# An attention front of a fused transformer kernel: text loads on another queue, roots, squares and sums in another order, small steps merged

## The chip, the cores and the metric

The kernel runs as one program on one core of a Trainium2 chip. The metric is the device time of one execution in microseconds; lower is better. The engines are called PE (TensorE), DVE (VectorE), ACT (ScalarE), POOL (GpSimd) and SP (SyncE, which here only issues transfers).

## What is computed

Sixteen images and sixteen texts go through one block. Three stages follow each other (cut to what matters here):

```python
h = einsum('bnk,ek->bne', patches16x16(x), W) + b        # 196 image tokens of 64
h = concatenate([h, txt], axis=1)                        # 708 tokens a sample
z = (h - mean) / sqrt(var + 1e-5)                        # over the 64 columns
q, k, v = split(z @ W_qkv + b_qkv)
q, k = q - mean(q), k - mean(k)
k2 = k*k / (sum(k*k) + 1e-7);  k2 = k2 / max(l2 norm over the tokens, 1e-12)
q2 = q*q / (sum(q*q) + 1e-7);  q2 = q2 / max(l2 norm over the columns, 1e-12)
h = h + (v + q2 @ (k2.T @ v) / sqrt(708)) @ W_out + b_out
h = h + ffn(layernorm(h))    # 4 heads x 4 experts of causal attention, gates, two layers
```

## The kernel before

The program has two parts. The **front** makes the tokens, the layer norm and the first attention (all lines up to the one that quotes `q2`). The **main part** is the `ffn` line, one sample after another, and begins on every engine with a wait for the semaphore `h2_done` at 8, which POOL raises once for each pair of samples. The change touches only the front.

The front works on pairs of samples (eight pairs, `PAIR = 2`, both samples side by side in 128 columns) and on six tiles of 128 tokens. A loop over `step` from -2 to 8 is written out once per engine, and every engine runs its instructions in the order of that text. In one step four pairs are in work: pair `tk = step + 2` has its patches multiplied, pair `nx = step + 1` is normalised, pair `mid = step` gets its keys and queries, pair `back = step - 1` gets its result. Every hand-over is a semaphore named after what was made.

What one step does, with the lines of the profile:

- PE: turns the normalised tokens (L1155, `xnt_psum`), two sums over the tokens of `back` (L1167 `KK`, L1170 `GT`), keys of `mid` (L1181), its value path (L1185, `vo_psum`), the small product `kvw_psum` of `back` (L1190), turns the squared keys (L1194, `k2t_psum`), queries (L1197), patches of `tk` (L1121, here called the token product), the result of `back` (L1207, `t2_psum`), turns the image tokens of `tk` (L1129 and L1130), fourth powers of the queries (L1215, `q4s_psum`).
- ACT: a root for the queries' lengths (L608), copies `XNT` (L612), squares the centred tokens (L616, `SQ`), copies out two parts of bank 6 (L620 `KKS`, L624 `GTB`), the root of the variance (L628), the root of the keys' length (L632), squares of keys (L637, `K2T`) and queries (L640, L643), the image tokens' bias and copies to `H` (L647 `TOKT`, L650, L651).
- DVE: sum, mean and centring of `nx` (L823, L825, L828), the keys' length (L832, L834), variance, epsilon and reciprocal (L837, L839, L842), the keys' scale (L847, L849), the value path added to `H` (L853), `KV1` and its scaled blocks `KVW` (L857, L864), the keys' normalisation (L868 to L875), and for the queries of `back` six small steps (L878 to L890), then `TMP` (L895).
- POOL: `XN` = centred tokens by the reciprocal root (L469), bias onto `H` (L472), `TMP` onto `H` (L478, which raises `h2_done`).

In the ACT text the root of the variance and the root of the keys' length stand ahead of `K2T`:

```python
act.wait_ge(S("var_rec"), nx + 1)          # L626
act.activation(RSTD, RVAR, ACT.Sqrt).then_inc(S("rstd"), 1)
act.wait_ge(S("k_len2"), back + 1)
act.activation(SN[:, 1:2], SN[:, 0:1], ACT.Sqrt).then_inc(S("k_len"), 1)
act.wait_ge(S("k_psum"), mid + 1)
act.activation(K2T[:, :], two_banks(2), ACT.Square, bias=BKQ[:, 0:1]).then_inc(S("k2t"), 1)
```

Ahead of the loop SP issues the weights `W1S` and the images `X` of all eight pairs (L403, L405). ACT issues the identity, the weights `W2S` and `W3S`, and the texts of all eight pairs in two pieces each (L591, L592), all of it ahead of its first arithmetic. Transfers issued by SP and by ACT are two queues of the same 16 DMA engines. The one-time `main_weights` on DVE (L798 to L814) stand in step -1 behind the variance's reciprocal.

## Time and profile before

| what | value |
|---|---|
| median of 3 runs (lowest to highest) | 1688.28 us (1685.89 to 1688.89) |
| the profiled execution, its own time | 1688.36 us |
| its span, first to last instruction | 1686.6 us |
| PE, DVE, ACT, POOL busy over the span | 85%, 78%, 55%, 42% |
| last `h2_done`, end of the front | 176.8 us after the span's start |

The span is one execution as the hardware profiler saw it; the 1.8 us between span and time lie around the first and last instruction. The busy shares are means over two parts that have little in common, so they tell nothing of the front, which is about a tenth of the time. Matmul ends are modelled, and a busy PE may run at either of its clock's two levels.

### The profile page before, as it was taken

To read this page: it belongs to the slowest core of one execution; us is meant where nothing else is said; L and a number is where in the kernel's file an instruction comes from. 1 tells how busy PE (TensorE), PEld (TensorE's weight loads), DVE (VectorE), ACT (ScalarE), POOL (GpSimd) and SP (SyncE) were. 2 spreads that over 40 slices of the span, in tenths; PEclk is the share of its full clock that TensorE was granted. 3 is DMA by queue.
4 is the path that set the end of the run, shared out by engine and by line. 5 is a ranking of instruction groups with operands and counts; after the bars stand their busy time and mean duration, and the time that the engine had idled before them with its cause. 6 is when DMAs were issued, how large, how long until landed. Compare 5 with 4: busy or idle time off the path is not lost.

```text
span 1686.6 us, 33054 instructions
## 1 busy us (share of the span) xinstructions
PE 1439.7 (85%) x12474; PEld 823.1 (49%) x12474; DVE 1310.8 (78%) x2680; ACT 932.2 (55%) x2023; POOL 716.4 (42%) x837
## 2 busy tenths in 40 slices
PE   3898378998989898989898989898989899989862
PEld 2777234454545454545454545454545454545331
DVE  1676488788888888888888898989898989887432
ACT  1433115766656565656566656666666666565740
POOL 1322532345444444444445454545454535442432
PEclk7899579999999999999999999999999999999985
DMA  8000235222323232323232222222222322230000
GB/s 316 1 1 1 30 49 62 34 39 34 43 35 43 34 43 34 43 34 43 35 42 34 37 32 38 33 37 34 36 32 36 41 35 43 35 43 2 7 5 4
DMA packets 59638, 65.83 MB, mean 39 GB/s; under 512 B 20312, under 2 KB 58200, under 8 KB 58456
## 3 DMA queue, kind: packets, MB, share of 16 engines
q1 hardware_dynamic: 55792, 60.25, 24.7%
q10 hardware_dynamic: 3688, 3.48, 0.7%
q8 instruction: 99, 1.62, 0.4%
q14 instruction: 59, 0.48, 0.1%
HBM read 13.31 MB, written 2.90 MB: 10 GB/s over the span
## 4 chain that ended last, share of the span: by engine, by line
PE 49%; DVE 31%; ACT 7%; issue 5%; POOL 5%; ACTq 2%; DMA 0%; SPq 0%; POOLq 0%; DVEq 0%
PE PS L1287 12%; DVE NM L913 11%; PE PS L1249 9%; PE PS L1264 8%; PE PS L1299 4%; POOL S L564 4%; ACT PT L667 4%; PE PS L1317 2%; DVE NP L913 2%; PE PS L1394 2%; PE PS L1267 2%; DVE OT L942 2%; DVE Y L1060 2%; PE PS L1399 1%; DVE YC L963 1%
## 5 line engine op out<-in xcount | busy, mean ns | idle before, releaser
L667 ACT ACTIVATE PT<-PS 128x392 f32<-128x392 f32 (+3 forms) x1408 | 690.1, 522 | 283.1 <-PE PS L1249 277.7
L913 DVE TENSOR_REDUCE NM<-PS 128x1 f32<-128x452 f32 (+4 forms) x1216 | 689.5, 586 | 162.1 <-PE PS L1264 105.7
L1264 PE MATMUL PS<-KA,QA 125*128 125x452 bf16 (+5 forms) x2048 | 490.7, 292 | 58.1 <-DVE NM L913 27.9
L1249 PE MATMUL PS<-QA,KA 128*128 128x392 bf16 (+3 forms) x1408 | 484.2, 346 | 64.6 <-ACT PT L667 57.6
L502 POOL TENSOR_SCALAR_AFFINE_SELECT PT<-PT 128x512 f32<-128x512 f32 (+1 forms) x384 | 249.0, 658 | 373.9 <-ACT PT L667 372.4
L1287 PE MATMUL PS<-PT,VA 128*32 128x196 f32 (+4 forms) x5120 | 306.0, 366 | 0.4 <-POOL PT L502 0.4
L1264 PEld LDWEIGHTS PS<-KA,QA 125*128 125x128 bf16 (+1 forms) x2048 | 181.5, 100 | 203.4 <-DVE NM L913 93.2
L1249 PEld LDWEIGHTS PS<-QA,KA 128*128 128x128 bf16 (+1 forms) x1408 | 143.8, 103 | 251.0 <-ACT PT L667 163.2
L1267 PE MATMUL PS<-MASKB,IDB 128*128 128x128 bf16 (+3 forms) x896 | 226.6, 253 | 0.0
L1287 PEld LDWEIGHTS PS<-PT,VA 128*32 128x32 f32 x5120 | 137.6, 109 | 151.5 <-issue 124.6
L564 POOL TENSOR_TENSOR S<-S,NEG_HALF 128x24 f32<-128x24 f32 x32 | 137.0, 4282 | 2.7
L913 DVE TENSOR_REDUCE NP<-PS 128x2 f32<-128x392 f32 (+1 forms) x192 | 113.3, 599 | 28.3 <-PE PS L1267 28.1
L1299 PEld LDWEIGHTS PS<-W3S,OT 128*128 128x128 f32 x768 | 102.5, 191 | 27.9 <-ACT NT L681 11.8
L1299 PE MATMUL PS<-W3S,OT 128*128 128x84 f32 x768 | 104.8, 273 | 8.2 <-ACT NT L681 4.7
L1267 PEld LDWEIGHTS PS<-MASKB,IDB 128*128 128x128 bf16 (+1 forms) x896 | 89.5, 100 | 31.0 <-issue 0.2
L716 ACT COPY QR<-PS 128x354 f32<-128x354 f32 x96 | 43.6, 454 | 62.9 <-PE PS L1370 62.9
L942 DVE TENSOR_TENSOR OT<-PS,MT 128x708 f32<-128x708 f32 x64 | 56.8, 888 | 14.8 <-PE PS L1287 12.3
L536 POOL TENSOR_TENSOR Q<-QR,Q 128x354 bf16<-128x354 f32 x64 | 63.4, 991 | 5.3
L561 POOL TENSOR_SCALAR S<-S 128x24 f32<-128x24 f32 x32 | 6.8, 212 | 136.4 <-DVE S L960 136.4
L534 POOL TENSOR_SCALAR Q<-QR 128x354 bf16<-128x354 f32 x64 | 39.2, 613 | 51.2 <-DVE QR L1019 49.0
L553 POOL TENSOR_TENSOR MIXP<-RAW,S 128x384 f32<-128x384 f32 x64 | 52.5, 896 | 7.7 <-DVE S L1057 6.6
L1370 PE MATMUL PS<-XFT,WQ 128*128 128x354 f32 x128 | 52.7, 495 | 2.2 <-ACT QR L716 2.2
(202 smaller groups left out, 1624.6 us busy)
## 6 DMA issues: line engine op xcount, KB each, us to landing
QA<-Q SPq DMA_DIRECT2D x192, 177.0 KB, 6.4
X<-in_x SPq DMA_DIRECT2D x8, 1176.0 KB, 17.1
KA<-K SPq DMA_DIRECT2D x128, 44.2 KB, 6.8
KA<-K2B SPq DMA_DIRECT2D x64, 44.2 KB, 7.0
MT<-MK SPq DMA_DIRECT2D x64, 44.2 KB, 4.4
out<-OUT SPq DMA_DIRECT2D x16, 160.0 KB
H<-in_txt ACTq DMA_DIRECT2D x8, 256.0 KB, 14.1
QA<-NT SPq DMA_DIRECT2D x32, 33.2 KB
```

What stands on the lines that cost most here:

```text
L502: pool.affine_select(out=PT[j][0:r, :, 0:r], in_=PT[j][0:r, :, 0:r], pattern=[[0, EXPERTS], [1, r]], compare_op=ALU.is_ge, fill=0.0, base= ...
L536: pool.tensor_tensor(low, src, mid, ALU.subtract).then_inc(S("q3"), 1)
L564: pool.tensor_tensor(S1[:, v + 1, :], S1[:, v, :], NEG_HALF, ALU.pow).then_inc(S(f"{name}_rstd"), 1)
L667: act.activation(PT[j][0:r, e0:e0 + ne, lo - j * P:lo - j * P + w], PS[0:r, ring_bank(S_BANKS, p, slot), 0:ne * w].rearrange("p (e w) -> p ...
L913: dve.tensor_reduce(dst, PS[0:r, ring_bank(M_BANKS, 1 - p, slot), 0:ne * w].rearrange("p (e w) -> p e w", e=ne), AX.X, ALU.max, negate=Tru ...
L942: stage(dve.tensor_tensor(OT[:, 0:SEQ], PS[:, PV_BANK:PV_BANK + 2, :].rearrange("p a w -> p (a w)")[:, 0:SEQ], MT[q][:, n, :], ALU.mult), ...
L1249: pe.matmul(PS[0:r, ring_bank(S_BANKS, p, slot), 0:ne * w], KA[p][:, n, j * P:j * P + r], QA[p][:, h0:h0 + ne, lo:lo + w], start=True, sto ...
L1264: mm = pe.matmul(bank[:, e * w:(e + 1) * w], QA[q][0:P - MROWS, n * EXPERTS + e0 + e, s0:s0 + r], KA[q][0:P - MROWS, n, lo:lo + w], start= ...
L1267: mm = pe.matmul(bank.rearrange("p (e w) -> p e w", e=ne)[:, :, w - r:w], IDB[:, 0:r], MASKB[:, 0:r].rearrange("p (e w) -> p e w", e=1).br ...
L1287: mm = pe.matmul(PS[32 * e:32 * e + 32, PV_BANK + bank, at:at + hi - lo], VA[q][0:r, j, n, :], PT[j][0:r, e, lo - j * P:hi - j * P], start ...
L1299: mm = pe.matmul(side(TILES * SELC)[:, t * SELC:(t + 1) * SELC], OT[:, t * P:(t + 1) * P], SEL[:, n, :], start=True, stop=True)
L1370: pe.matmul(side(hi - lo), w, XFT[p][:, lo:hi], start=True, stop=True).then_inc(S("proj"), 1)
```

## The change

Texts are issued by SP, each pair's two pieces behind that pair's images. On ACT `K2T` stands ahead of the two roots; the root of the variance takes epsilon and the division by 64 in (bias and scale) and the reciprocal follows on DVE; the scaled blocks `KVW` move from DVE to ACT, behind the root of the keys' length and ahead of the queries' square; `KKS` shrinks to one column. On DVE the mean is folded into the centring, the variance comes ahead of the keys' length and waits for the squares directly, `KKD` is read from PSUM behind both `GTB` copies, the reciprocal of the root comes behind `main_weights`, and the queries' six small steps become three. Two sums (`k2s`, `q2s`) stay in PSUM. On PE the small product `kvw_psum` comes behind the turned keys and waits also for `kk`. `XC` and `SQ` are kept sample by sample instead of tile by tile, so `XN` is read and written in pieces of 64.

```diff
@@ SP
             for i in range(PAIRS):
                 sp.dma_start(X[:, i, :, :, :], a["x"][i, :, :, :, :]).then_inc(S(f"x_in{i}"), 16)
+                b = slice(i * PAIR, (i + 1) * PAIR)
+                sp.dma_start(H[:, b, 2:TILES, :], a["txt"][:, b, 2:TILES, :]).then_inc(S(f"txt_in{i}"), 16)
+                sp.dma_start(H[IMG_TAIL:P, b, 1, :], a["txt"][IMG_TAIL:P, b, 1, :]).then_inc(S(f"txt_in{i}"), 16)
@@ POOL
-                    pool.tensor_tensor(XN[:, nx % 2, :, :].rearrange("p t (b e) -> p t b e", b=PAIR), XC[:, :, :, :], per_token(RSTD),
+                    pool.tensor_tensor(XN[:, nx % 2, :, :].rearrange("p t (b e) -> p b t e", b=PAIR),
+                                       XC[:, :, :].rearrange("p (b t) e -> p b t e", b=PAIR), per_batch(RSTD),
                                        ALU.mult).then_inc(S("xn"), 1)
@@ ACT
-            txt(0)
-            txt(1)
             act.dma_start(W3S[:, :], a["w3"]).then_inc(S("w3_in"), 16)
-            for i in range(2, PAIRS):
-                txt(i)
...
-                    act.copy(KKS[:, :], PS[:, 6, KK_AT:KK_AT + P + 1]).then_inc(S("kks"), 1)
+                    act.copy(KKS[:, :], PS[:, 6, KK_AT + P:KK_AT + P + 1]).then_inc(S("kks"), 1)
...
-                if 0 <= nx < PAIRS:
-                    act.wait_ge(S("var_rec"), nx + 1)
-                    at_least(act, "xn", nx)
-                    act.activation(RSTD, RVAR, ACT.Sqrt).then_inc(S("rstd"), 1)
-                if BACK:
-                    act.wait_ge(S("k_len2"), back + 1)
-                    at_least(act, "k_scale", back)
-                    act.activation(SN[:, 1:2], SN[:, 0:1], ACT.Sqrt).then_inc(S("k_len"), 1)
                 if MID:
                     act.wait_ge(S("k_psum"), mid + 1)
...
                     act.activation(K2T[:, :], two_banks(2), ACT.Square, bias=BKQ[:, 0:1]).then_inc(S("k2t"), 1)
+                if 0 <= nx < PAIRS:
+                    act.wait_ge(S("var"), nx + 1)
...
+                    act.activation(STD, VAR, ACT.Sqrt, bias=EPS[:, 0:1], scale=1.0 / E).then_inc(S("std"), 1)
+                if BACK:
+                    act.wait_ge(S("k_len2"), back + 1)
...
+                    act.activation(SN[:, 1:2], SN[:, 0:1], ACT.Sqrt, scale=float(SEQ)).then_inc(S("k_len"), 1)
+                    act.wait_ge(S("kv1"), back + 1)
+                    act.wait_ge(S("k_scale"), back + 1)
...
+                        act.activation(KVW[eb, eb], KV1[eb, :], ACT.Copy, scale=SN[eb, 3:4]).then_inc(S("kvw"), 1)
@@ DVE
-                    stage(dve.tensor_scalar(MEAN, MEAN, 1.0 / E, None, ALU.mult), "mean")
-                    dve.wait_ge(S("mean"), nx + 1)
                     at_least(dve, "xn", nx)
-                    stage(dve.tensor_tensor(XC[:, :, :, :], pair(nx), per_token(MEAN), ALU.subtract), "centred")
+                    stage(dve.scalar_tensor_tensor(XC[:, :, :], SUM.rearrange("p (k o) -> p k o", o=1).broadcast_to((P, TB, E)), -1.0 / E,
+                                                   pair_rows(nx), ALU.mult, ALU.add), "centred")
+                    dve.wait_ge(S("squared"), nx + 1)
...
+                    stage(dve.reduce_sum(VAR, SQ[:, :, :], AX.X), "var")
...
+                    dve.wait_ge(S("gt"), 2 * (back + 1))
...
+                    stage(dve.tensor_tensor(KKD[:, :], PS[:, 6, KK_AT:KK_AT + P], IDENT, ALU.mult), "kk")
...
+                    dve.wait_ge(S("std"), nx + 1)
+                    stage(dve.reciprocal(RSTD, STD), "rstd")
...
-                        stage(dve.tensor_scalar(KVW[eb, eb], KV1[eb, :], SN[eb, 3:4], None, ALU.mult), "kvw")
...
-                    stage(dve.tensor_scalar(NQ2, NQ2, NORM_EPS, None, ALU.max), "nq_max")
...
+                    stage(dve.tensor_tensor(QLEN, q2s, NQ, ALU.max), "nq")
                     dve.wait_ge(S("nq"), back + 1)
...
+                    stage(dve.reciprocal(FQ, QLEN), "fq")
@@ PE
-                if BACK:
-                    pe.wait_ge(S("kks"), back + 1)
-                    pe.wait_ge(S("gt"), 2 * (back + 1))
-                    pe.matmul(PS[:, 6, KVW_AT:KVW_AT + E], GTB[:, :], VOW[:, :], start=True, stop=True).then_inc(S("kvw_psum"), 1)
                 if MID:
                     pe.wait_ge(S("k2t"), mid + 1)
...
                     mm.then_inc(S("k2t_psum"), 1)
+                if BACK:
+                    pe.wait_ge(S("kks"), back + 1)
+                    pe.wait_ge(S("gt"), 2 * (back + 1))
+                    pe.wait_ge(S("kk"), back + 1)
+                    pe.matmul(PS[:, 6, KVW_AT:KVW_AT + E], GTB[:, :], VOW[:, :], start=True, stop=True).then_inc(S("kvw_psum"), 1)
```

ACT in one full step of the front, before, from the squares of the centred tokens (`ST` is the array that holds all small statistics, `SN` the keys' lengths):

```order
L616 ACTIVATE SQ<-XC 128x768
L620 COPY KKS<-PS 128x129
L624 COPY GTB<-PS 64x64 x2
L628 ACTIVATE ST<-ST 128x12
L632 ACTIVATE SN<-SN 128x1
L637 ACTIVATE K2T<-PS,BKQ 128x768
L640 ACTIVATE Q2T<-PS,BKQ 128x768
L643 ACTIVATE Q4T<-Q2T 128x768
```

and the same place with the change:

```order
L618 ACTIVATE SQ<-XC 128x768
L622 COPY KKS<-PS 128x1
L626 COPY GTB<-PS 64x64 x2
L631 ACTIVATE K2T<-PS,BKQ 128x768
L636 ACTIVATE ST<-ST,EPS 128x12
L640 ACTIVATE SN<-SN 128x1
L646 ACTIVATE KVW<-KV,SN 64x64 x2
L650 ACTIVATE Q2T<-PS,BKQ 128x768
```

`K2T` has moved ahead of both roots, and the two `KVW` blocks stand between the roots and the queries' squares.

DVE in a full step, before, from the queries' sums of `back` to the keys' length (the rows `ST<-ST` are small statistics):

```order
L878 TENSOR_SCALAR ST<-PS 128x12
L881 RECIPROCAL ST<-ST 128x12
L884 TENSOR_TENSOR ST<-ST 128x12
L886 TENSOR_SCALAR ST<-ST 128x12
L888 RECIPROCAL ST<-ST 128x12
L890 TENSOR_TENSOR ST<-ST 128x12
L895 TENSOR_TENSOR TMP<-PS,ST 128x384 x2
L823 TENSOR_REDUCE ST<-H 128x12
L825 TENSOR_SCALAR ST<-ST 128x12
L828 TENSOR_TENSOR XC<-H,ST 128x768
L832 TENSOR_TENSOR KKD<-KKS,IDENT 128x128
L834 TENSOR_REDUCE SN<-KKD 128x1
```

and with the change:

```order
L882 TENSOR_SCALAR PS<-PS 128x12
L886 TENSOR_TENSOR ST<-PS,ST 128x12
L888 RECIPROCAL ST<-ST 128x12
L893 TENSOR_TENSOR TMP<-PS,ST 128x384 x2
L833 TENSOR_REDUCE ST<-H 128x12
L836 SCALAR_TENSOR_TENSOR XC<-ST,H 128x768
L840 TENSOR_REDUCE ST<-SQ 128x12
L846 TENSOR_TENSOR KKD<-PS,IDENT 128x128
L848 TENSOR_REDUCE SN<-KKD 128x1
```

Three small steps ahead of `TMP` and the mean behind the sum are gone, and the variance now stands ahead of the keys' length.

PE in a full step, before, from the value path to the token product:

```order
L1185 MATMUL PS<-VOBD,XNT 128x128 x6
L1190 MATMUL PS<-VOW,GTB 128x64
L1194 MATMUL PS<-IDENT,K2T 128x128 x6
L1197 MATMUL PS<-XNT,WQBD 128x512
L1197 MATMUL PS<-XNT,WQBD 128x256
L1121 MATMUL PS<-X,W1S 64x196 x12
```

and with the change:

```order
L1183 MATMUL PS<-VOBD,XNT 128x128 x6
L1188 MATMUL PS<-IDENT,K2T 128x128 x6
L1194 MATMUL PS<-VOW,GTB 128x64
L1197 MATMUL PS<-XNT,WQBD 128x512
L1197 MATMUL PS<-XNT,WQBD 128x256
L1119 MATMUL PS<-X,W1S 64x196 x12
```

The small product has moved behind the turned keys; the rest stands as it stood.

## Rows read from the trace of the kernel before

**Rows 1.** Windows view, engine busy times and granted clock, two steps of the front

```profile
core 0: us, PE busy (x) PEld busy (x) DVE busy (x) ACT busy (x) POOL busy (x), PEclk, DMA share, GB/s
54.00:70.70 16.70, 15.90 (x133) 13.92 (x132) 11.80 (x27) 6.96 (x18) 3.23 (x2) 1.00 0.01 2
...
87.90:105.10 17.20, 15.14 (x111) 12.16 (x110) 12.59 (x28) 6.09 (x15) 5.05 (x3) 0.90 0.00 1
```

**Rows 2.** Chain that ended last, opening: start us, length us, what

```profile
5.84 6.80 ACTq L591
...
33.50 0.43 ACT TOKT L647
```

**Rows 3.** Timeline of PE, first token product: start us, length us, what

```profile
10.13 4.19 PE L1121 MATMUL PS<-X,W1S 128*64 128x196 f32 x24
```

**Rows 4.** DMA view, opening: issues, KB each, median us to landing

```profile
X<-in_x SPq DMA_DIRECT2D x8, 1176.0 KB, 17.1
...
W3S<-in_w ACTq DMA_DIRECT2D x1, 434.0 KB, 26.2
```

**Rows 5.** Timeline, step -1: first and last of the main weights; POOL

```profile
39.62 0.16 DVE L798 CAST IDB<-IDENT 128x128 bf16<-128x128 f32 x1
...
40.10 1.47 POOL L469 TENSOR_TENSOR XN<-XC,ST 128x768 f32<-128x768 f32 x1 [36.51 <-ACT ST L628]
...
40.80 0.06 DVE L814 MEMSET WV<- 1x4 f32 x1
...
41.53 1.81 POOL L472 TENSOR_TENSOR H<-H,BVO 128x768 f32<-128x768 f32 x1
```

**Rows 6.** Chain that ended last: token products of four pairs, one mean

```profile
51.00 2.17 PE PS L1121 x24
...
64.57 2.14 PE PS L1121 x24
...
88.81 1.04 DVE ST L825
...
98.31 2.79 PE PS L1121 x24
...
132.97 2.53 PE PS L1121 x24
```

**Rows 7.** Timeline, a full step: ACT ahead of the roots, PE's wait

```profile
108.95 0.44 ACT L624 COPY GTB<-PS 64x64 f32<-64x64 f32 x2
...
111.40 0.90 ACT L637 ACTIVATE K2T<-PS,BKQ 128x768 f32<-128x768 f32 x1
...
112.35 0.87 PE L1194 MATMUL PS<-IDENT,K2T 128*128 128x128 f32 x6 [2.07 <-ACT K2T L637]
```

**Rows 8.** Timeline of PE, from one image turn to the next

```profile
53.76 0.30 PE L1129 MATMUL PS<-IDENT,TOKT 128*128 128x128 f32 x1 [0.62 <-ACT TOKT L647]
...
62.40 0.87 PE L1194 MATMUL PS<-IDENT,K2T 128*128 128x128 f32 x6 [0.80 <-ACT K2T L637]
...
68.08 0.27 PE L1129 MATMUL PS<-IDENT,TOKT 128*128 128x128 f32 x1
```

**Rows 9.** Source view of two DVE lines: ns min/median/max over the program

```profile
L825 DVE TENSOR_SCALAR ST<-ST x8: 173/1026/1033, 36.2 to 140.4; 128x12 f32<-128x12 f32 x8
...
L1010 DVE TENSOR_TENSOR AN<-AC,S x16: 559/978/984, 181.9 to 1399.7; 128x384 f32<-128x384 f32 x16
```

**Rows 10.** Chain that ended last: queries of the last two pairs, the end

```profile
147.72 2.58 PE PS L1197 x4
...
160.51 1.31 PE PS L1197 x4
...
174.98 1.81 POOL H L478
```

**Rows 11.** Timeline of DVE, last pair: first small step and `TMP`

```profile
172.46 0.17 DVE L878 TENSOR_SCALAR ST<-PS 128x12 f32<-128x12 f32 x1 [2.19 <-PE PS L1207]
...
173.88 1.02 DVE L895 TENSOR_TENSOR TMP<-PS,ST 128x384 f32<-128x384 f32 x2
```

More of the change, by code:

```diff
@@ L241, in build @@
         CM = sb("CM", [P, 2], stack=first)
-        XC = sb("XC", [P, TILES, PAIR, E], stack=first)
-        SQ = sb("SQ", [P, TILES, PAIR, E], stack=first)
+        XC = sb("XC", [P, PAIR * TILES, E], stack=first)
+        SQ = sb("SQ", [P, PAIR * TILES, E], stack=first)
         XN = sb("XN", [P, 2, TILES, P], stack=first)
@@ L249, in build @@
         Q4T = sb("Q4T", [P, PADDED], stack=first)
-        KKS = sb("KKS", [P, P + 1], stack=first)
+        KKS = sb("KKS", [P, 1], stack=first)
         KKD = sb("KKD", [P, P], stack=first)
@@ L255, in build @@
         TMP = sb("TMP", [P, TILES, PAIR, E], stack=first)
-        ST = sb("ST", [P, 14, TILES * PAIR], stack=first)
-        (MEAN, VAR, VARE, RVAR, RSTD, K2S, K2SE, RK, NQ, Q2E, RQ, NQ2, NQ3, FQ) = (ST[:, n, :] for n in range(14))
+        ST = sb("ST", [P, 9, TILES * PAIR], stack=first)
+        (SUM, VAR, STD, RSTD, K2SE, RK, NQ, QLEN, FQ) = (ST[:, n, :] for n in range(9))
+        EPS = sb("EPS", [P, 1], stack=first)
         SN = sb("SN", [P, 4], stack=first)
@@ L382, in pair, with pair_rows @@
             return H[:, i * PAIR:(i + 1) * PAIR, :, :].rearrange("p b t e -> p t b e")
+        def pair_rows(i):
+            return H[:, i * PAIR:(i + 1) * PAIR, :, :].rearrange("p b t e -> p (b t) e")
         def two_banks(bank, width=PADDED):
@@ L458, in _ @@
                      (WV[:, :, :], 0.0), (WQ[E:P, :, :], 0.0), (WK[E:P, :], 0.0), (NEG_HALF, -0.5), (K2N[:, :, P:P + 1], 1.0),
-                     (KVW[0:E, P:P + 1], 1.0), (KVW[E:P, P + 1:P + 2], 1.0)]
+                     (KVW[0:E, P:P + 1], 1.0), (KVW[E:P, P + 1:P + 2], 1.0), (EPS[:, :], LN_EPS)]
             for n, (dst, value) in enumerate(zeros):
@@ L615, in _ @@
                     at_least(act, "var", nx)
-                    act.activation(SQ[:, :, :, :], XC[:, :, :, :], ACT.Square).then_inc(S("squared"), 1)
+                    act.activation(SQ[:, :, :], XC[:, :, :], ACT.Square).then_inc(S("squared"), 1)
                 if BACK:
@@ L637, in _ @@
                     act.activation(K2T[:, :], two_banks(2), ACT.Square, bias=BKQ[:, 0:1]).then_inc(S("k2t"), 1)
+                if 0 <= nx < PAIRS:
+                    act.wait_ge(S("var"), nx + 1)
+                    if nx == 0:
+                        act.wait_ge(S("zeroed"), 13)
+                    act.activation(STD, VAR, ACT.Sqrt, bias=EPS[:, 0:1], scale=1.0 / E).then_inc(S("std"), 1)
+                if BACK:
+                    act.wait_ge(S("k_len2"), back + 1)
+                    at_least(act, "k_scale", back)
+                    act.activation(SN[:, 1:2], SN[:, 0:1], ACT.Sqrt, scale=float(SEQ)).then_inc(S("k_len"), 1)
+                    act.wait_ge(S("kv1"), back + 1)
+                    act.wait_ge(S("k_scale"), back + 1)
+                    at_least(act, "t2_psum", back)
+                    for b in range(PAIR):
+                        eb = slice(b * E, (b + 1) * E)
+                        act.activation(KVW[eb, eb], KV1[eb, :], ACT.Copy, scale=SN[eb, 3:4]).then_inc(S("kvw"), 1)
+                if MID:
                     act.wait_ge(S("q_psum"), mid + 1)
@@ L855, in _ @@
                 if BACK:
+                    dve.wait_ge(S("k_len"), back + 1)
+                    stage(dve.tensor_scalar(SN[:, 2:3], SN[:, 1:2], NORM_EPS * float(SEQ) ** 0.5, None, ALU.max), "k_len_max")
+                    dve.wait_ge(S("k_len_max"), back + 1)
+                    at_least(dve, "kvw", 2 * back)
+                    stage(dve.reciprocal(SN[:, 3:4], SN[:, 2:3]), "k_scale")
                     dve.wait_ge(S("kvw_psum"), back + 1)
-                    stage(dve.scalar_tensor_tensor(KV1[:, :], BVW[:, :], KKS[:, P:P + 1], PS[:, 6, KVW_AT:KVW_AT + E],
+                    dve.wait_ge(S("kks"), back + 1)
+                    stage(dve.scalar_tensor_tensor(KV1[:, :], BVW[:, :], KKS[:, 0:1], PS[:, 6, KVW_AT:KVW_AT + E],
                                                    ALU.mult, ALU.add), "kv1")
-                    dve.wait_ge(S("kv1"), back + 1)
-                    dve.wait_ge(S("k_scale"), back + 1)
-                    at_least(dve, "t2_psum", back)
-                    for b in range(PAIR):
-                        eb = slice(b * E, (b + 1) * E)
-                        stage(dve.tensor_scalar(KVW[eb, eb], KV1[eb, :], SN[eb, 3:4], None, ALU.mult), "kvw")
                 if MID:
```

47 lines of the change are left out of this document (14 added, 33 removed).

## The prediction

> **What bounds the kernel now.** Only the front is changed, so the busy shares over the whole span say nothing; I read the chain that ended last for the front, then the timeline of one of its steps, and the windows view for the clock. Two things bound it. In the opening the chain runs through ACT's own issues of text transfers: one of them alone holds ACT for 6.80 us, and ACT's first arithmetic, `TOKT` of pair 0, starts at 33.50 [rows 2]. The token product it waits for was over at 10.13 + 4.19 = 14.32 [rows 3]. For 19.2 us ACT holds up everybody while it waits to hand over transfers that are not needed yet.
>
> In the steps the chain is a ring through four engines. The reader should see that the token products of pairs 3 and 7 start at 64.57 and 132.97 [rows 6]: 68.40 us for four steps, 17.10 each. PE has less than that to do. From one image turn to the next it takes 68.08 - 53.76 = 14.32 us, of which it waits 0.80 for `K2T`: 13.52 of work and small gaps, with the granted clock at 1.00, its level of 2.4 GHz [rows 1, 8]. In the later steps that wait is 2.07 us [rows 7], the mean clock is 0.90 [rows 1], and part of the work runs at 1.2 GHz: 2.79 for a token product instead of 2.14 [rows 6], 2.58 for the queries instead of 1.31 [rows 10]. So a step costs 17.10 where 13.5 would do, because `K2T` comes late: on ACT it stands behind two roots, which stand behind DVE's variance chain, and that chain starts with the result of the previous pair.
>
> **The change part by part. Opening.** ACT keeps three issues and a table load, which end long before 14.32, so `TOKT` starts at 14.3: 19.2 us earlier. What arrives must keep up. Text 0 is now third on SP's queue, needed at about 16; images 1 are fifth, needed at about 17. The median image landed 17.1 us after its issue with all eight in flight and the texts beside them [rows 4], so the second comes before that; `W3S` is no longer behind two texts on its queue. I count no loss. Inside step -1 there is one: the reciprocal of the root now stands behind the main weights on DVE. They ended at 40.86, `XN` had started at 40.10 [rows 5]. Three small steps in front of them go (mean, epsilon, reciprocal; 0.17 us undisturbed [rows 9], 0.21 with the hand-over), one comes behind: 40.86 - 0.63 + 0.21 = 40.44, that is 0.3 later. `XN` itself gets broken rows: no row has this shape; its bounds are today's 1.47 and the 1.81 of the bias onto `H`, which is broken the same way [rows 5], and I take 1.81 as the nearer. Together 0.7 later. In full steps PE asks for `XN` long after, so there this costs nothing. **Gain 18.5.**
>
> **Step 1.** Pair 2's token product starts at 51.00, pair 3's at 64.57 [rows 6]. PE's wait of 0.80 goes [rows 8]. **Gain 0.8.**
>
> **Four full steps.** `K2T` now follows `GTB`, which ends at 108.95 + 0.44 = 109.39. With its own time, 112.35 - 111.40 = 0.95 with the hand-over, PE could turn the keys at 110.34; PE was ready at 112.35 - 2.07 = 110.28 [rows 7]. Of the chain in front of `GTB`, three of six small steps before `TMP` go, 3 x 0.21 = 0.63. So `K2T` is there at 109.7 and PE comes at 110.1, without the small product that moves behind: about 0.4 us to spare. The mean gives nothing. It takes 1.04 us in the chain [rows 6] against 0.17 undisturbed [rows 9], because POOL is adding the previous `TMP` to `H` meanwhile. Its place is taken by the centring, with two operands in SBUF. Another such two-operand step, the norm in the main part (L1010), takes 559 ns at best and 978 in the median [rows 9], with POOL at work beside it. So I let the centring wait for POOL as the mean did, and the chain is no shorter there.
>
> The Trainium skill speaks here against the merge ("SBUF — State Buffer", section "Who interferes with whom"): a DVE instruction with two SBUF inputs contends with a GpSimd instruction that reads SBUF, and the later one stands still for the whole of the other. By it the centring waits for POOL's addition; no row of before shows this line beside POOL. If the centring ran through, the chain would have 0.9 more to spare and the sum would be the same.
>
> With `K2T` in time PE is the bound: 13.52 a step, since its waits and the fall of its clock go together. 4 x (17.10 - 13.52) = 14.3. What else moves is covered by that: the two roots, `KVW` on ACT (two blocks, with 3 us of queries and token product to cover them), the small product behind `kk`, sums kept in PSUM. Their costs have no rows; none can be below nothing, and anything up to the 0.4 us in `K2T`'s chain is free, after that it counts in full, four or five times. **Gain 14.3.**
>
> **Last pairs.** From pair 7's token product at 132.97 to the end of the front at 174.98 + 1.81 = 176.8: the token product falls from 2.53 to 2.14 [rows 6], the queries of pair 6 from 2.58 to 1.31 [rows 10], the wait for `K2T` of 2.07 recurs there and goes. At the very end nothing covers DVE: the six small steps from 172.46 to 173.88 [rows 11] lose 0.63, and `kk`, which now waits for `GTB`, comes 0.3 later. 0.39 + 1.27 + 2.07 + 0.63 - 0.3 = **4.1.**
>
> **Sum.** 18.5 + 0.8 + 14.3 + 4.1 = 37.7 us. Against the profiled execution: 1688.36 - 37.7 = **1650.7**; that execution is within 0.1 us of the median of the three runs, so no correction. The main part starts behind the same wait and keeps its length.
>
> **The rivals.** First, `K2T` or `kk` is still late: the 0.4 us is a difference of long chains, and every added cost without a row lies in it. With PE waiting 1 us a step its clock stays up, as in the step of 0.80 [rows 1, 8]: 5 us in all, 1655.7. With the clock falling again, 0.65 + 1.27 more a step [rows 6, 10], 9.6 in five: 1665.3. For it speaks how small the margin is; against it, that `K2T` has left the longest piece of its chain behind.
>
> Second, text 0 or images 1 come late. `W3S`, behind two texts and against the images, landed 26.2 us after its issue [rows 4], at about 30. If text 0 landed so, 14 of the opening's gain would go: 1665. Against it: it now lies directly behind the first images in one queue.
>
> Third, the steps do not change, since PE's wait has another cause than the roots: only the opening counts, 1688.36 - 18.5 = 1669.9. Against it stands the 0.80 step, where everything else is the same.
>
> Fourth, the loser: PE's clock stays at its lower level through the front. The first token product took 4.19 us where later ones take 2.14 [rows 3, 6], so PE starts slow; if short waits in every step, the new one for `kk` among them, kept it there, 13.5 us of work would be about 27 a step. Six steps at 27 instead of 17.1 cost 59, less the opening's 18.5: 1729. It decides from a step of 17.1 + 18.5/6 = 20.2 us on. Against it: the clock of 1.00 in a step with a wait in it [rows 1].
>
> **How the numbers follow.** Forecast 0.70, first rival 0.18, second 0.05, third 0.04, fourth 0.02, anything else 0.01. The predicted time is the forecast's, 1650.7. Downwards: if the clock is already up in the second token product and what follows it, since PE no longer idles for 20 us there, 2 to 4 us go, and a step may lack some of the gaps in the 13.52; 5 us in all, 1645.5. Upwards the range goes to 1662, which takes in two thirds of the first rival (1655.7 to 1665.3), and leaves the second to fourth out: some 0.8 in all. A measurement of this kernel can tell about 0.2%, 3.4 us. All cases but the fourth and a small remainder are faster by more: faster 0.97, same 0.01, slower 0.02.
>
> **What would show it.** `TOKT` of pair 0 at 14 to 15 us with no long text issue on ACT; the token products of pairs 3 to 7 13.3 to 13.8 us apart; no wait of PE for `K2T` over 0.3 us, and a granted clock near 1.00 in the full steps; the centring at 1.8 to 1.9 us beside POOL's addition, not 0.96; the front's end near 139 instead of 176.8. The prediction is wrong if the steps are 15 us or longer, if the second token product waits for its images, or if the main part changes its length by more than 2 us.

## The result and the profile after

The changed kernel takes **1650.19 us** (median of 4 runs, 1649.69 to 1652.77) beside 1688.59 us for the kernel before on the same chip (4 runs): the ratio is 0.9775, its 95% interval 0.9755 to 0.9795. The prediction was 1650.7. The profiled execution took 1650.08 us with a span of 1648.1.

The chain that ended last, changed kernel, opening and token products (start us, length us, what); it answers to [rows 2, 3, 5, 6]:

```profile
13.54 0.43 ACT TOKT L657
...
20.06 0.24 DVE ST L851
...
20.44 1.48 POOL XN L480
...
24.40 2.93 PE PS L1179 x4
27.33 2.56 PE PS L1183 x12
...
31.98 2.17 PE PS L1119 x24
...
44.58 2.14 PE PS L1119 x24
...
97.87 2.13 PE PS L1119 x23
```

`TOKT` of pair 0 starts at 13.54 instead of 33.50, right behind the first token product; no text issue stands in the chain any more. Pair 2's token product starts 19.0 us earlier (51.00 before), and from pair 3's to pair 7's it takes 53.29 us, 13.32 a step instead of 17.10. But the keys of pair 0 (L1179) and its VO products (L1183) take 2.93 and 2.56, twice as long as in later steps.

Windows view, changed kernel: the opening in three stretches, then two full steps; it answers to [rows 1]:

```profile
core 0: us, PE busy (x) PEld busy (x) DVE busy (x) ACT busy (x) POOL busy (x), PEclk, DMA share, GB/s
9.00:15.00 6.00, 5.38 (x33) 3.62 (x33) 1.62 (x9) 0.85 (x3) 0.00 (x0) 1.00 1.06 404
15.00:21.00 6.00, 3.12 (x29) 1.95 (x27) 4.25 (x13) 3.14 (x6) 0.56 (x1) 0.90 1.04 391
21.00:32.00 11.00, 9.14 (x34) 6.72 (x36) 6.59 (x8) 2.76 (x5) 5.88 (x4) 0.59 1.01 388
...
57.83:71.16 13.33, 13.33 (x110) 11.48 (x109) 9.55 (x20) 6.65 (x17) 5.07 (x4) 1.00 0.00 1
71.16:84.48 13.32, 13.32 (x109) 11.47 (x109) 9.55 (x20) 6.64 (x17) 5.06 (x4) 1.00 0.00 1
```

In the full steps PE is busy 13.33 of 13.33 us at a granted clock of 1.00, so it bounds them. In the opening the clock falls: 0.59 from 21 to 32 us.

Timeline of one full step, changed kernel: POOL's addition, DVE's centring, ACT around `K2T`; it answers to [rows 7]:

```profile
63.40 1.81 POOL L490 TENSOR_TENSOR H<-H,TMP 128x768 f32<-128x768 f32 x1 [4.28 <-DVE TMP L893]
64.21 1.81 DVE L836 SCALAR_TENSOR_TENSOR XC<-ST,H 128x768 f32<-128x768 f32 x1
66.85 0.43 ACT L626 COPY GTB<-PS 64x64 f32<-64x64 f32 x2
67.75 0.90 ACT L631 ACTIVATE K2T<-PS,BKQ 128x768 f32<-128x768 f32 x1 [0.47 <-PE PS L1179]
68.55 0.29 ACT L636 ACTIVATE ST<-ST,EPS 128x12 f32<-128x12 f32 x1
68.75 0.19 ACT L640 ACTIVATE SN<-SN 128x1 f32<-128x1 f32 x1
```

`K2T` stands ahead of both roots and waits for PE's own keys, 0.47 us: what was PE's wait for ACT (2.07) is now ACT's wait for PE.

The end of the front, chain, changed kernel; it answers to [rows 10, 11]:

```profile
131.00 0.35 ACT KVW L646
131.37 0.35 ACT KVW L646
...
131.76 2.36 PE PS L1207 x12
...
134.15 0.19 DVE PS L882
...
135.93 1.81 POOL H L490
```

The last addition ends at 137.73 instead of 176.78, 39.05 us earlier. The rest of the span is 1510.4 us, before 1509.8. Over all runs below it lies between 1507.9 and 1512.4 with no relation to the edit, so a median moves by a microsecond or two by itself. The runs are therefore compared by the front's end and the token products in the trace, and by the median only beside it.

### The profile page after: what moved, and what is told of

It reads as the page before. It is cut to its first block, busy times and chain, and to the rows that moved or that the text cites. A ratio compares the mean times of both kernels' runs of the same rounds, so it can differ in the third digit from the quotient of the medians.

```text
span 1648.1 us, 32960 instructions
## 1 busy us (share of the span) xinstructions
PE 1421.9 (86%) x12410; PEld 818.6 (50%) x12474; DVE 1291.9 (78%) x2624; ACT 936.5 (57%) x2039; POOL 716.9 (43%) x838
## 4 chain that ended last, share of the span: by engine, by line
PE 50%; DVE 30%; ACT 7%; POOL 5%; issue 5%; DMA 1%; SPq 0%; POOLq 0%; ACTq 0%
PE PS L1287 12%; DVE NM L911 12%; PE PS L1249 9%; PE PS L1264 8%; PE PS L1299 4%; POOL S L576 4%; ACT PT L677 4%; PE PS L1317 3%; DVE NP L911 2%; DVE OT L940 2%; PE PS L1394 2%; PE PS L1267 2%; DVE Y L1058 2%; PE PS L1399 1%; DVE YC L961 1%
## 5 line engine op out<-in xcount | busy, mean ns | idle before, releaser
L1249 PE MATMUL PS<-QA,KA 128*128 128x392 bf16 (+3 forms) x1344 | 460.1, 345 | 65.7 <-ACT PT L677 58.9
## 6 DMA issues: line engine op xcount, KB each, us to landing
X<-in_x SPq DMA_DIRECT2D x8, 1176.0 KB, 13.9
```

The costliest lines, as they stand in the source:

```text
L1249: pe.matmul(PS[0:r, ring_bank(S_BANKS, p, slot), 0:ne * w], KA[p][:, n, j * P:j * P + r], QA[p][:, h0:h0 + ne, lo:lo + w], start=True, sto ...
```

## The experiments

In the table, token products start as the timeline lists them (0.07 us ahead of the chain's figure), a step is the time from pair 3's to pair 7's by four, and the ratio is to the kernel before on the same chip (its medians there were 1686.84 to 1688.59).

| kernel | pair 2's token product | step | front ends | median us | ratio, 95% interval |
|---|---|---|---|---|---|
| before | 50.93 | 17.10 | 176.78 | 1688.59 | |
| changed | 31.91 | 13.32 | 137.73 | 1650.19 | 0.9775, 0.9755 to 0.9795 |
| before, texts on SP | 31.56 | 17.24 | 158.60 | 1669.67 | 0.9893, 0.9878 to 0.9907 |
| changed, texts on ACT | 48.89 | 13.33 | 153.94 | 1667.79 | 0.9883, 0.9868 to 0.9897 |
| before, `K2T` first | 49.99 | 14.39 | 164.08 | 1675.87 | 0.9936, 0.9913 to 0.9958 |
| the same, product and `KVW` moved | 49.52 | 13.80 | 159.82 | 1671.26 | 0.9910, 0.9893 to 0.9928 |
| changed, `K2T` behind the roots | 32.12 | 14.11 | 142.44 | 1653.94 | 0.9806, 0.9790 to 0.9822 |
| the same with six small steps | 32.29 | 14.85 | 147.02 | 1657.62 | 0.9818, 0.9804 to 0.9833 |
| changed, six small steps | 32.41 | 13.48 | 140.37 | 1653.81 | 0.9799, 0.9784 to 0.9813 |
| changed, `KVW` on DVE | 31.49 | 13.33 | 137.14 | 1649.64 | 0.9783, 0.9768 to 0.9798 |
| changed, sum in PSUM | 32.53 | 13.32 | 138.96 | 1649.84 | 0.9782, 0.9767 to 0.9796 |
| changed, other opening order | 30.99 | 13.33 | 137.41 | 1648.11 | 0.9771, 0.9756 to 0.9785 |
| the same, PE kept busy | 27.82 | 13.33 | 132.93 | 1645.20 | 0.9754, 0.9737 to 0.9770 |
| the same, PE warm from the start | 26.78 | 13.33 | 131.85 | 1643.09 | 0.9741, 0.9727 to 0.9754 |

One piece of a front's end moves by itself: the last `t2`, which takes 2.36 us in the chain of the changed kernel above. Timeline, with the texts on ACT and then with the sum in PSUM; neither edit touches the end of the front:

```profile
148.72 1.61 PE L1213 MATMUL PS<-KVW,Q2T 128*128 128x130 f32 x12 [1.39 <-ACT KVW L652]
```

```profile
132.38 2.97 PE L1209 MATMUL PS<-KVW,Q2T 128*128 128x130 f32 x12 [1.39 <-ACT KVW L646]
```

The granted clock over these three is 0.65 (changed kernel), 1.00 and 0.50. From pair 7's token product to the front's end the three kernels take 39.93, 39.16 and 40.54 us, so up to 1.4 us of a difference at the front's end can be this alone.

### Which queue issues the texts

The edit to the kernel before; in the changed kernel it is undone in the same lines.

```diff
             for i in range(PAIRS):
                 sp.dma_start(X[:, i, :, :, :], a["x"][i, :, :, :, :]).then_inc(S(f"x_in{i}"), 16)
+                b = slice(i * PAIR, (i + 1) * PAIR)
+                sp.dma_start(H[:, b, 2:TILES, :], a["txt"][:, b, 2:TILES, :]).then_inc(S(f"txt_in{i}"), 16)
+                sp.dma_start(H[IMG_TAIL:P, b, 1, :], a["txt"][IMG_TAIL:P, b, 1, :]).then_inc(S(f"txt_in{i}"), 16)
...
-            txt(0)
-            txt(1)
             act.dma_start(W3S[:, :], a["w3"]).then_inc(S("w3_in"), 16)
-            for i in range(2, PAIRS):
-                txt(i)
```

> The kernel before with nothing but the text transfers moved to SP's queue. My theory: TOKT of pair 0 at 14 us, the token products of pairs 3 to 7 still 17.1 us apart; 1688.4 - 19 = 1669.4 us (1667 to 1671.5). Rival (without the long idle of the opening PE's clock is higher and the steps shorten too): steps of 15 us or less and 1660 or below.

> The changed kernel with the text transfers back on ACT's queue. My theory (opening and steps are two separate terms): TOKT of pair 0 is back at 33 to 34 us, ACT again shows long text issues, the steps stay 13.3 us apart; the front ends 18 to 20 us later, 1669 us (1667 to 1671). Rival (part of the opening's gain comes from the new orders on ACT and DVE, not from the queue): the time rises by 10 to 15 us only, 1660 to 1665.

Both went the way of the theory: 1669.67 us with steps of 17.24, and 1667.79 us with steps of 13.33. Opening and steps are two separate terms. They don't quite add up: the texts alone end the front 18.2 us earlier, everything else alone 22.8, both together 39.05 and not 41.0. Windows view over the keys and VO of pair 0, changed kernel with texts on ACT and then the changed kernel:

```profile
44.10:47.00 2.90, 2.89 (x18) 2.36 (x19) 1.73 (x2) 1.92 (x3) 0.00 (x0) 1.00 0.00 0
```

```profile
24.40:27.10 2.70, 2.70 (x4) 1.51 (x5) 1.05 (x2) 0.84 (x1) 0.00 (x0) 0.50 1.07 404
27.10:29.70 2.60, 2.60 (x14) 2.58 (x13) 0.23 (x1) 1.09 (x2) 0.90 (x1) 0.50 1.05 377
```

With texts on ACT the products run at a granted clock of 1.00 and the other edits shorten the opening by 2.0 us (50.93 to 48.89). With texts on SP the same products run at 0.50, the 1.2 GHz level; that part is lost, and 0.35 us with it (31.56 to 31.91).

### What makes the steps long

The order on ACT alone, in the kernel before (each activation with its waits):

```diff
+                if MID:
+                    act.activation(K2T[:, :], two_banks(2), ACT.Square, bias=BKQ[:, 0:1]).then_inc(S("k2t"), 1)
                 if 0 <= nx < PAIRS:
...
                     act.activation(RSTD, RVAR, ACT.Sqrt).then_inc(S("rstd"), 1)
                 if BACK:
...
                     act.activation(SN[:, 1:2], SN[:, 0:1], ACT.Sqrt).then_inc(S("k_len"), 1)
                 if MID:
-                    act.activation(K2T[:, :], two_banks(2), ACT.Square, bias=BKQ[:, 0:1]).then_inc(S("k2t"), 1)
```

> The kernel before with nothing but K2T moved ahead of the two roots on ACT. My theory (the roots ahead of K2T are the cause of the long steps): PE comes to the turn at 110.28 and could have K2T at 110.34, so the wait falls from 2.07 to about 0.1 and the clock stays up; token products 13.5 to 13.8 us apart; 1688.4 minus 17 to 19, that is 1670.5 us (1669 to 1673). Rival 1 (the order alone does little, the shorter small steps and the merged centring are what counts): 1682 to 1688. Rival 2 (half of it: K2T 1 us late, clock up): 1675.

This missed. The step is 14.39 over four and 14.64 in the later ones, not 13.5 to 13.8, and the median is 1675.87, the second rival's figure. Timeline of a later step, that kernel:

```profile
93.38 1.61 PE L1208 MATMUL PS<-KVW,Q2T 128*128 128x130 f32 x12 [0.32 <-DVE KVW L865]
...
102.55 0.41 PE L1191 MATMUL PS<-VOW,GTB 128*128 128x64 f32 x2
103.38 0.88 PE L1195 MATMUL PS<-IDENT,K2T 128*128 128x128 f32 x6 [0.43 <-ACT K2T L629]
...
91.23 2.09 DVE L865 TENSOR_SCALAR KVW<-KV,SN 64x64 f32<-64x64 f32 x2
...
91.17 1.82 POOL L472 TENSOR_TENSOR H<-H,BVO 128x768 f32<-128x768 f32 x1
```

The order alone takes PE's wait for `K2T` from 2.07 to 0.43 us, and the granted clock stays at 1.00 in these steps. But the ring now closes over other pieces: `KVW` on DVE stands beside POOL's bias addition, 2.09 us for two small blocks, and PE waits 0.32 for it ahead of `t2`. So the order was the largest piece and not the whole. The next kernel adds the two moves that bear on these pieces.

```diff
-                    pe.matmul(PS[:, 6, KVW_AT:KVW_AT + E], GTB[:, :], VOW[:, :], start=True, stop=True).then_inc(S("kvw_psum"), 1)
                 if MID:
                     pe.wait_ge(S("k2t"), mid + 1)
...
                     mm.then_inc(S("k2t_psum"), 1)
+                if BACK:
+                    pe.matmul(PS[:, 6, KVW_AT:KVW_AT + E], GTB[:, :], VOW[:, :], start=True, stop=True).then_inc(S("kvw_psum"), 1)
...
-                        dve.tensor_scalar(KVW[eb, eb], KV1[eb, :], SN[eb, 3:4], None, ALU.mult)
+                        act.activation(KVW[eb, eb], KV1[eb, :], ACT.Copy, scale=SN[eb, 3:4])
```

> The kernel before with three edits and no others: K2T ahead of the two roots on ACT (as in the run with that alone), the small product of KVW behind the turn of K2T on PE, and KVW's two blocks on ACT. The run with K2T alone had steps of 14.64 us in its later part, with three pieces of idle PE in each: about 0.1 us ahead of the small product, 0.43 for K2T, 0.32 for KVW, whose step on DVE stood 1.8 to 2.1 us beside POOL's addition. My theory: the 0.32 goes with KVW's move; with the product out of the way PE waits for K2T alone, some 0.4 to 0.7 us, steps of 13.9 us, front 3 to 4 us shorter than in that run: 1672 us (1670.5 to 1673.5). Rival (the loss comes back as a longer wait for K2T, since the same ring of DVE and POOL sets the period): steps stay at 14.4 us or more, 1675.

As the theory had it: 13.80 a step where 13.9 was expected, 1671.26 us. One wait is left (timeline, that kernel):

```profile
115.01 0.87 PE L1192 MATMUL PS<-IDENT,K2T 128*128 128x128 f32 x6 [0.26 <-ACT K2T L629]
```

Now from the other side, with the order alone undone in the changed kernel, and then with the six small steps ahead of `TMP` undone too.

> The changed kernel with K2T put behind the two roots on ACT again, all else as changed. My theory: the second root waits for the k length until 68.4 and ends at 68.65, so K2T ends at 69.55 where PE wants it at 68.89; PE waits 0.7 us a step with its clock up, steps of 14.0 us: 1650.2 + 6 x 0.7 = 1654.4 us (1653 to 1657). Rival 1 (the clock falls again as in the kernel before): steps of 16 to 17 us, 1664 to 1668. Rival 2 (the order on ACT does not matter): 1650 to 1651.

```diff
-                    dve.tensor_scalar(q2s, t2_part(P, P + 2), DIV_EPS, NORM_EPS, ALU.add, ALU.mult)
-                    dve.tensor_tensor(QLEN, q2s, NQ, ALU.max)
-                    dve.reciprocal(FQ, QLEN)
+                    dve.tensor_scalar(Q2E, t2_part(P, P + 2), DIV_EPS, None, ALU.add)
+                    dve.reciprocal(RQ, Q2E)
+                    dve.tensor_tensor(NQ2, NQ, RQ, ALU.mult)
+                    dve.tensor_scalar(NQ2, NQ2, NORM_EPS, None, ALU.max)
+                    dve.reciprocal(NQ3, NQ2)
+                    dve.tensor_tensor(FQ, NQ3, RQ, ALU.mult)
```

> The changed kernel with two parts undone: K2T behind the two roots, and the six small steps ahead of TMP as before. My theory: K2T about 0.7 + 0.6 us late, so the steps are at least 13.3 + 1.3 = 14.6 us: 1650.2 + 6 x 1.3 + 0.7 = 1659 us if PE's clock stays up, up to 17 us a step and 1668 if it falls as before. Rival (the roots are not the cause): under 1654.

> The changed kernel with the six small steps ahead of TMP as before, all else as changed. My theory (PE is the bound, K2T had 0.4 to 0.5 us to spare): TMP 0.6 us later in each step moves K2T from 67.75 to about 68.05, which costs 0.1 us a step at most; the very end loses 0.7; 1651.2 us (1650.7 to 1651.9). Rival (the small steps stand in the ring): 6 x 0.6 + 0.7 = 4.3 us, 1654.5.

PE's turn of `K2T` with the order undone, and with both undone, and the windows view of that step:

```profile
84.72 0.87 PE L1189 MATMUL PS<-IDENT,K2T 128*128 128x128 f32 x6 [0.56 <-ACT K2T L640]
```

```profile
87.11 0.87 PE L1194 MATMUL PS<-IDENT,K2T 128*128 128x128 f32 x6 [1.30 <-ACT K2T L640]
```

```profile
74.58:89.43 14.85, 13.55 (x110) 11.52 (x109) 9.96 (x23) 6.87 (x16) 5.05 (x3) 1.00 0.00 1
```

Both came out near what was expected (14.0 and 14.6 us a step, 1654.4 and 1659 us). The order alone costs 14.11 - 13.32 = 0.79 a step. The small steps cost 14.85 - 14.11 = 0.74 a step where `K2T` is late, and 13.48 - 13.32 = 0.16 where it is first: three steps of 0.2 count in full in the ring and almost nothing once PE bounds it. The clock stays at 1.00 with a wait of 1.30 a step; it had fallen to 0.89 to 0.90 with 2.07. So the 3.78 us a step are no sum of edits: the order undone in the changed kernel loses 0.79, the order alone in the kernel before gains 2.71 of them, and all edits without the order and the small steps gain 17.10 - 14.85 = 2.25. Either way the granted clock is back at 1.00, so whichever edit comes first takes the part that the clock gives back. Between 13.80 (order, product and `KVW`) and 13.48 (everything but the small steps) lie 0.32 us of the other edits on DVE and ACT, which were not tried one by one.

The run with the six steps alone missed: 1653.81 us lies outside 1650.7 to 1651.9 and near the 1654.5 of its rival. But the rival wanted 0.6 us a step, and the steps show 0.16. Its front ends 2.64 us later, not 1.0: 0.50 in the opening, which this edit doesn't touch before pair 0's end (the first token product starts between 9.67 and 10.40 in these runs, only the last run's at 9.11; here at 10.11), 0.63 in four steps, 1.50 in the last pairs, where 0.7 was expected. 0.62 of that 1.50 is the last `t2`, 2.97 us here. Its median holds some of the main part's own scatter besides.

### Two parts that should not matter

```diff
-                        act.activation(KVW[eb, eb], KV1[eb, :], ACT.Copy, scale=SN[eb, 3:4])
+                        dve.tensor_scalar(KVW[eb, eb], KV1[eb, :], SN[eb, 3:4], None, ALU.mult)
```

and, in a kernel of its own, with the centring reading `sums` and PE waiting for it ahead of VO, which goes into that bank:

```diff
-                    dve.reduce_sum(SUM, pair_rows(nx), AX.X)
+                    sums = PS[:, 5, T2_END:T2_END + TB]
+                    dve.reduce_sum(sums, pair_rows(nx), AX.X)
...
+                    at_least(pe, "centred", min(mid + 2, PAIRS))
```

> The changed kernel with KVW's two blocks on DVE as before. My theory: in the steps KVW is needed only 2 us later, PE's steps stay 13.3 us; DVE's steps there stand still for POOL's bias addition, but K2N has slack; in the last pairs, where POOL is idle, 0.2 to 0.5 us less: 1650.0 us (1649.4 to 1650.6). Rival (moving KVW to ACT freed DVE's chain): 0.5 us or more a step, 1653 or above.

> The changed kernel with the row sum of the centring written to PSUM instead of SBUF, so that the centring has one input in SBUF. If the centring's 1.81 us come from two inputs in SBUF beside POOL's addition, as the Trainium skill says, it takes 0.96 us here (and the one of 2.44 us in the opening too); if they have another cause, it stays 1.8. My theory of the time: K2T waits for PE's own keys, so the time is the same within 0.5 us, 1650.2. Rival (the centring stands in the ring): 0.85 us a step less, 1645.

`KVW` on DVE changes no step (13.33). Timeline of DVE and POOL in a full step, that kernel:

```profile
70.13 1.98 DVE L866 TENSOR_SCALAR KVW<-KV,SN 64x64 f32<-64x64 f32 x2
...
70.20 1.86 POOL L484 TENSOR_TENSOR H<-H,BVO 128x768 f32<-128x768 f32 x1
```

The two blocks stand beside POOL's addition again, but in a full step a token product stands between them and `t2`, so PE doesn't wait. In the last pairs there is none (timeline of PE, that kernel: one step behind the last token product, and the end):

```profile
112.12 1.61 PE L1207 MATMUL PS<-KVW,Q2T 128*128 128x130 f32 x12 [1.34 <-DVE KVW L866]
...
131.92 1.61 PE L1207 MATMUL PS<-KVW,Q2T 128*128 128x130 f32 x12 [1.21 <-DVE KVW L866]
```

At the very end, with POOL idle, PE waits 1.21 us for `KVW` instead of 1.39, 0.18 less, as expected. One step after the last token product it waits 1.34, where it doesn't wait in the changed kernel. So the last `t2` starts 34.53 us behind pair 7's token product, in the changed kernel 33.96: here the move to ACT is worth 0.57 us, and the expectation had the sign wrong. That the front still ends 0.18 us sooner from that product (39.75, changed kernel 39.93) is the last `t2`, 1.61 us and not 2.35; the time of 1649.64 us came out as expected by luck.

With the sum in PSUM (that kernel, all eight centrings, and POOL beside one of them):

```profile
L837 DVE SCALAR_TENSOR_TENSOR XC<-PS,H x8: 956/956/958, 17.3 to 104.8; 128x768 f32<-128x768 f32 x8
```

```profile
64.01 1.81 POOL L490 TENSOR_TENSOR H<-H,TMP 128x768 f32<-128x768 f32 x1 [4.29 <-DVE TMP L894]
...
64.84 0.96 DVE L837 SCALAR_TENSOR_TENSOR XC<-PS,H 128x768 f32<-128x768 f32 x1
```

With one input in SBUF the centring takes 0.96 us beside POOL's addition, with two it took 1.81. This is what the Trainium skill states ("SBUF — State Buffer", section "Who interferes with whom"): two SBUF inputs on DVE contend with a GpSimd instruction that reads SBUF. The steps are 13.32 in both, so the 0.85 us was off the path, as the prediction had assumed. This front ends 1.23 us later, 0.62 of it in the opening, which started 0.67 later, and 0.61 in the last pairs by the `t2` of 2.97 us.

### What the opening still loses

Three kernels, each with the edits of the one ahead of it. The first loads ACT's table of roots at the start, lets ACT make `TOKT` of pair 1 ahead of the root of pair 0, and DVE the reciprocal of pair 0 ahead of the main weights. The second lets PE transpose the identity into an unused bank in its pauses (5, 14 and 6 times in the opening, 7 and 9 in the last pair). The third adds 18 such transposes between the identity's arrival and `W2S`'s.

```diff
+            act.wait_ge(S("zeroed"), 13)
+            act.activation(SN[:, 1:2], EPS[:, :], ACT.Sqrt)
...
+                if nx == 0:
+                    token_rows()
                 if 0 <= nx < PAIRS:
                     act.wait_ge(S("var"), nx + 1)
...
-                if step == -1:
-                    main_weights()
...
                     stage(dve.reciprocal(RSTD, STD), "rstd")
+                if step == -1:
+                    main_weights()
```

```diff
+            def keep_busy(n):
+                for _ in range(n):
+                    pe.transpose(PS[:, 2, 0:P], IDENT, IDENT)
```

```diff
+            pe.wait_ge(S("ident_in"), 16)
+            keep_busy(18)
             attention_weights()
```

> The changed kernel with another order in the opening only: ACT loads the table of roots before its first work, transposes no more than before but takes TOKT of pair 1 ahead of the root of pair 0, and DVE takes the reciprocal of pair 0 ahead of the main weights. My theory: TOKT of pair 1 starts at 17.6 instead of 19.36 and XN of pair 0 at 19.4 instead of 20.44; the second table load of 1.28 us is gone; the token product of pair 2 starts 1.0 to 1.5 us earlier, with keys and VO still slow at 2.9 and 2.8 us: 1649.0 us (1648.3 to 1649.7). Rival 1 (PE's clock stays up because its pauses are shorter): keys and VO fall to 1.5 us each as well, 1646.5. Rival 2 (something else, the loads or the main weights, holds the opening): 1650.

The order alone brings 0.9 us at pair 2's token product, and 1.5 counted from the first token product, which started 0.60 later here (10.27); the median is 1648.11 us. Timeline of PE, changed kernel and then that kernel:

```profile
19.91 0.45 PE L1127 MATMUL PS<-IDENT,TOKT 128*128 128x128 f32 x1 [2.45 <-ACT TOKT L657]
```

```profile
19.25 0.30 PE L1133 MATMUL PS<-IDENT,TOKT 128*128 128x128 f32 x1 [0.83 <-ACT TOKT L637]
...
22.07 1.54 PE L1159 MATMUL PS<-IDENT,XN 128*128 128x128 f32 x6 [2.41 <-POOL XN L480]
24.50 2.93 PE L1185 MATMUL PS<-XNT,WKBD 128*128 128x512 f32 x4 [0.89 <-ACT XNT L616]
```

PE's wait for `TOKT` fell from 2.45 to 0.83 us, but the next one grew from 1.40 to 2.41, and the keys still take 2.93. The pause only moved.

> As the run with the other opening order, and PE fills its pauses with transposes of the identity into an unused bank: 5 before the image turn of pair 1, 14 behind it, 6 while XNT is copied, and in the last pair 7 before and 9 behind the small product of KVW. My theory (the pauses are why PE's clock is low there): keys and VO of pair 0 take 1.5 us each instead of 2.9 and 2.8, the last t2 1.6 instead of 2.35; 3 to 3.5 us less than the run with the order alone, 1646 us (1645 to 1647.5). Rival (the clock does not come back in so short a time, or the filling itself delays PE): the same as that run within 0.7 us, or longer.

```profile
21.29 0.87 PE L1163 MATMUL PS<-IDENT,XN 128*128 128x128 f32 x6 [0.89 <-POOL XN L480]
...
23.05 1.56 PE L1193 MATMUL PS<-XNT,WKBD 128*128 128x512 f32 x4 [0.24 <-ACT XNT L616]
24.45 1.50 PE L1197 MATMUL PS<-VOBD,XNT 128*128 128x128 f32 x12
...
127.71 1.61 PE L1223 MATMUL PS<-KVW,Q2T 128*128 128x130 f32 x12 [0.41 <-ACT KVW L653]
```

With the pauses filled the products behind them run at the faster level: keys 1.56, VO 1.50. In both kernels with filled pauses the keys take 1.56 us, in all eight kernels with texts on SP and open pauses 2.93. The Trainium skill says the same of the cause ("TensorE: Matmul & The Clock Gate", section "What's actually happening"): the slow clock is the default, and activity releases it. Pair 2's token product starts 3.17 us earlier than with the order alone, 0.60 of it because this opening started earlier (first token product at 9.67, there 10.27). The last pairs are 1.3 us shorter, as the last `t2` takes 1.61 us and 2.97 with the order alone. Two kernels with open pauses have 1.61 there too, so for the end the filling isn't shown to be the cause. In all the front ends 4.5 us earlier, more than the 3 to 3.5 expected; the medians differ by 2.9.

> As the run in which PE fills its pauses, and PE also transposes the identity 18 times from the identity's arrival (about 3.3 us) until W2S is there at 8.1. In every run so far the first token product takes about 4 us where later ones take 2.2, though the windows view puts the granted clock at 1.00 there. My theory (PE starts slow because it did nothing before, whatever that row says): the three small products of the weights and the first token product take half, 0.8 and 2.2 us, TOKT of pair 0 starts at 11.3 to 12.2 instead of 13.7, everything behind it as much earlier: 1643.3 us (1642.4 to 1644.5). Rival 1 (images 0 arrive only while the product runs): it keeps 4 us, 1645. Rival 2 (the product is faster but text 0 or images 1 are late then): TOKT earlier, the token product of pair 2 the same within 0.7 us, 1644.6 to 1645.5.

The time is the expected one (1643.09), but the mechanism came only in part: the front ends 1.1 us earlier than with the pauses filled alone, where the medians differ by 2.1, so half of that difference is the main part's scatter. The three small products took 0.4 us each instead of 0.6, but the first token product still 3.45. Windows view, that kernel, before and inside that product (it starts at 9.11):

```profile
8.20:9.10 0.90, 0.89 (x6) 0.81 (x6) 0.80 (x4) 0.00 (x0) 0.00 (x0) 1.00 1.02 390
9.10:10.00 0.90, 0.90 (x11) 0.78 (x12) 0.78 (x5) 0.00 (x0) 0.00 (x0) 0.95 1.27 413
10.00:11.00 1.00, 1.00 (x8) 0.73 (x6) 0.84 (x5) 0.00 (x0) 0.00 (x0) 0.50 1.01 414
```

The eighteen transposes ended at 7.06 and PE stood until 8.21; the clock fell inside the product, with PE busy again. So `TOKT` starts at 12.60 instead of 13.70, 1.1 us of the 1.5 to 2.4 expected, and images 0 were there at 9.11. Whether a longer filling would bring the rest was not tried. This version is the shortest of all: its front ends 5.9 us earlier than the changed kernel's.

## Why the prediction was right

**Opening, 18.5; measured 19.0.** Some of the agreement is luck. `TOKT` moved by 33.50 - 13.54 = 19.96, not 19.2: this opening started 0.46 earlier (9.67 instead of 10.13), and its first token product took 3.82 instead of 4.19. Neither comes from the edit: in the kernel before with the texts on SP the product starts at 10.40 and takes 4.19. From `TOKT` to pair 2's token product it lost 0.9 (17.43 before, 18.37 now) where the prediction had 0.7, but of another make-up. DVE's sum of pair 0, which `TOKT` leads to, in the kernel before and in the changed kernel:

```profile
35.22 0.95 DVE L823 TENSOR_REDUCE ST<-H 128x12 f32<-128x768 f32 x1 [23.80 <-ACT H L651]
```

```profile
15.01 0.95 DVE L833 TENSOR_REDUCE ST<-H 128x12 f32<-128x768 f32 x1 [4.05 <-ACT H L661]
```

From this sum to `XN` it takes 5.43 us now and took 4.88, so the new order (main weights ahead of the reciprocal, three small steps gone) cost 0.55, not 0.3: the prediction counted 0.21 for it with the hand-over, and from its start to `XN` it is 0.38. Of that 0.25 came back ahead of the sum (1.47 from `TOKT` instead of 1.72), because PE turned the image in 0.30 and 0.27 us instead of 0.45 and 0.42. The 0.3 that is left between `TOKT` and `XN` (6.90, before 6.60) equals the forecast by chance. The broken rows of `XN` cost nothing: it takes 1.47 as before, so the row of the bias was the wrong neighbour. The other 0.6 is the clock: VO (2.77 us, before 2.28) and the turned keys (1.00, before 0.82) run slower than in the kernel before. The prediction had the clock only as a possible gain, in the lower end of its range; the second token product did fall from 4.19 to 2.21 us, but behind it PE waits 2.45 for `TOKT` of pair 1 and the clock is gone again. That loads would not hold up anything is confirmed: nobody waits for a text or for images 1, and SP's own long issues (up to 2.79 us) hold up nobody. The run with the texts alone moved shows this term by itself.

**Step 1, 0.8; measured 13.57 - 12.60 = 0.97.**

**Four full steps, 14.3; measured 15.1.** PE became the bound, as forecast, at 13.32 and not 13.52: some 0.2 us of the 13.52 go with the pause (PE's busy time is 13.55 in the step with a wait of 1.30 above, 13.32 in the steps without one). Both halves of the gain are there, the wait and the clock. The margin was larger than the 0.4 estimated: `GTB` ends at 67.28, so with 0.95 for `K2T` it could be there at 68.23, and PE comes at 68.89, 0.66 later. But `K2T` also waits 0.47 for PE's own keys, which the prediction did not have, and so is there 0.19 ahead of PE. One sentence of the prediction was too simple: the steps were not long only because `K2T` stands behind two roots. With the order alone the step is 14.39, and with the roots still ahead and six small steps the other edits bring it to 14.85. The sum held because it took PE's own work as the floor once nobody keeps PE waiting, whichever edits bring that about. It had the product's place and the small steps in its margin (0.63 for the steps, 0.74 measured where they count), but `KVW`'s move only as a possible cost, not as the end of a wait of 0.32 that the order alone leaves.

**The centring** waits for POOL's addition, 1.81 us, inside the 1.8 to 1.9 of the prediction, and no step is longer for it.

**Last pairs, 4.1; measured 3.95.** The tail from the first small step to the end fell by 0.74 (4.32 to 3.58), 0.63 predicted. Against that stand `kk`'s wait, 0.2 and not 0.3 at the small product (1.00 of idle PE instead of 0.78), and two things that were not in the sum: `KVW` as two blocks of 0.35 on ACT, and a last `t2` of 2.35 instead of 2.10 at a lower clock. With the 1.61 or 2.97 us of that `t2` in other kernels this term would be 4.7 or 3.3, so its closeness is in part luck.

**Sum.** 19.0 + 1.0 + 15.1 + 3.9 = 39.0 us at the front's end. The main part was 0.6 longer in that execution, so 38.5 us in the span and 38.3 in the time; 37.7 was forecast. Of the rivals, late text or images and the low clock in the whole front did not come, and the steps did change. A late `K2T` came in kernels with only some of the edits, also with `K2T` first (0.43 and 0.26), and at waits of up to 1.30 a step the clock stayed up, as the first rival had assumed.
